# State updates of the SSM stage in front of the intra-chunk products instead of behind the scores

### What is the reference?

```python
zxbca = x @ W_in.T
x_t, z_t, b_t, c_t, a_log = split(zxbca)
decay = exp(-exp(a_log))
def step(states, inp):
    xt, bt, ct, dec = inp
    states = states * dec[:, :, None, None] + xt[..., None] * bt[:, :, None, :]
    yt = einsum('bhpn,bhn->bhp', states, ct) + xt * D
    return states, yt
y = y * silu(z_t)          # then a layer norm over 2048, gamma, beta, and @ W_out.T
```

### Which lines change?

On TensorE `unit_updates` of a half-unit leaves the place right behind the scores of the same half-unit (the end of the previous one's turn, and once before the loop) and stands in front of its `unit_intra`, behind the projections of x and B and the transposes of x of the next half-unit. On VectorE `unit_states(u)` is issued behind `b_weighted(u + 1)` instead of ahead of it; only the last half-unit of a batch row, which has no next one, keeps its place. Nothing else is changed: `unit_updates`, `unit_states` and their waits are the same.

```diff
@@ TensorE, ssm_unit
                         project_x(u + 1)
                         project_b(u + 1)
                         x_turn(u + 1)
+                    unit_updates(u)
                     unit_intra(u)
                     if not ahead:
                         project_z(u)
...
                     unit_from_states(u)
                     project_z(u)
                     unit_scores(u + 1)
-                    unit_updates(u + 1)
...
                 unit_scores(u)
-                unit_updates(u)
                 for u in range(2 * b * HP, 2 * (b + 1) * HP):
                     ssm_unit(u)
@@ VectorE, ssm_unit
                 def ssm_unit(u):
-                    unit_states(u)
                     if u == 2 * HP * (b + 1) - 1:
+                        unit_states(u)
                         return
                     b_weighted(u + 1)
+                    unit_states(u)
                     decay_scan(u + 1, 0)
                     decay_scan(u + 1, 1)
                     c_decayed(u + 1)
```

### What does the profiler show before the change?

How to read it: one execution, slowest core, us unless ns; L and a number is a source line. 1 busy time by engine, 2 the same in 40 slices (tenths; PEclk the granted TensorE clock), 3 DMA queues, 4 the chain that set the end, 5 groups by cost and what they waited for, 6 DMA issues and landing times.

```text
span 1709.6 us, 30300 instructions
## 1 busy us (share of the span) xinstructions
PE 1606.2 (94%) x11260; PEld 1345.0 (79%) x11260; DVE 1175.9 (69%) x2023; ACT 790.8 (46%) x1453; POOL 744.7 (44%) x580
## 2 busy tenths in 40 slices
PE   5998999899899999999969989998998999999988
PEld 4887777798788888787958867777977888888878
DVE  4335888675777788877852358886757777777767
ACT  5334555455344444444643345554553444444445
POOL 1455444452234444554514544444522344555535
PEclk9999999999999999999989999999999999999999
DMA  2333000000254433441023330100002543344400
GB/s 80 108 110 123 19 38 1 1 11 15 80 181 129 128 124 124 130 134 35 20 68 109 109 123 20 38 1 1 11 20 81 185 125 124 124 134 131 132 26 25
DMA packets 60064, 135.71 MB, mean 79 GB/s; under 512 B 8128, under 2 KB 12736, under 8 KB 59408
## 3 DMA queue, kind: packets, MB, share of 16 engines
q1 hardware_dynamic: 59920, 133.79, 24.2%
HBM read 130.81 MB, written 2.95 MB: 78 GB/s over the span
## 4 chain that ended last, share of the span: by engine, by line
PE 67%; DVE 11%; POOL 8%; issue 7%; ACT 5%; DMA 1%; SPq 0%; DVEq 0%; ACTq 0%; POOLq 0%
PE ps L596 31%; PE ps L657 5%; PE ps L978 4%; PE ps L1002 4%; PE ps L695 4%; PE ps L940 3%; POOL silu_g L486 3%; PE ps L1014 3%; POOL rb L499 2%; POOL fw_lo L468 2%; DVE hid L1463 2%; PE ps L633 2%; PE ps L989 2%; PE ps L835 2%; PE ps L816 2%
## 5 line engine op out<-in xcount | busy, mean ns | idle before, releaser
L596 PE MATMUL ps<-xnT_hi,w_in_hi 128*128 128x512 f32 x512 | 222.6, 435 | 0.0
L596 PE MATMUL ps<-xnT_lo,w_in_hi 128*128 128x512 f32 x512 | 203.6, 398 | 0.0
L596 PE MATMUL ps<-xnT_hi,w_in_lo 128*128 128x512 f32 x512 | 202.9, 396 | 0.0
L499 POOL TENSOR_TENSOR rb<-ra,rb 128x512 f32<-128x512 f32 x80 | 117.4, 1468 | 184.4 <-DVE rb L1700 184.1
L459 POOL TENSOR_TENSOR w_in_lo<-w_raw,w_in_hi 128x1024 fp32r<-128x1024 f32 x32 | 84.3, 2634 | 230.4 <-ACT w_in_hi L1060 230.4
L1825 DVE TENSOR_TENSOR_SCAN lmat<-dec,ident 128x512 f32<-128x512 f32 x128 | 160.5, 1294 | 0.0
L559 POOL TENSOR_TENSOR yt<-yg,sz 128x512 f32<-128x512 f32 x64 | 83.6, 1306 | 155.9 <-ACT sz L1381 148.9
L1463 DVE TENSOR_TENSOR hid<-ps,silu_g 128x512 f32<-128x512 f32 (+1 forms) x80 | 55.1, 688 | 140.0 <-POOL silu_g L486 105.2
L596 PE MATMUL ps<-xnT_hi,fw_hi 128*128 128x512 f32 x312 | 129.5, 415 | 20.5 <-issue 14.3
L468 POOL TENSOR_TENSOR fw_lo<-fw_raw,fw_hi 128x512 fp32r<-128x512 f32 (+1 forms) x56 | 60.7, 1087 | 173.6 <-ACT fw_hi L1090 115.4
L1847 DVE TENSOR_TENSOR mt<-ps,lmat 128x512 f32<-128x512 f32 x128 | 82.5, 686 | 65.0 <-PE ps L978 65.0
(11 more groups left out here) (202 smaller groups left out, 4665.9 us busy)
## 6 DMA issues: line engine op xcount, KB each, us to landing
dec<-dec_dram SPq DMA_DIRECT2D x64, 512.0 KB, 3.8
w_raw<-in_w_in SPq DMA_DIRECT2D x32, 512.0 KB, 4.8
wdec<-dec_dram SPq DMA_DIRECT2D x128, 128.0 KB, 3.8
pdec<-dec_dram SPq DMA_DIRECT2D x128, 128.0 KB, 3.7
fw_raw<-in_fw SPq DMA_DIRECT2D x40, 384.0 KB, 3.2
w_raw<-in_w_qkv SPq DMA_DIRECT2D x8, 768.0 KB, 4.1
comb<-comb_dram SPq DMA_DIRECT2D x8, 512.0 KB, 3.9
w_out<-in_w_o SPq DMA_DIRECT2D x2, 2048.0 KB, 11.8
```

The source lines that it names most:

```text
L499: nc.gpsimd.tensor_tensor(rb[:, k], ra[:, k], rb[:, k], ALU.add).then_inc(a_rot.sem, 1)
L596: mm = nc.tensor.matmul(out, left(l, k), right(r, k), start=(j == 0), stop=(j == len(steps) - 1))
```

### What were the times without the change?

| what | value |
| --- | --- |
| median of 3 runs | 1709.31 us (1706.76 to 1713.83) |
| span of the profiled execution | 1709.6 us |
| PE busy over the span | 1606.2 us (94%) |
| DVE, ACT, POOL busy | 69%, 46%, 44% |
| chain that ended last | PE 67%, DVE 11%, POOL 8%, issue 7%, ACT 5% |
| scores of one half-unit to the next (612.63 and 622.90 on the timeline) | 10.27 us |
| recurrence, 64x64, L1863 | 384 instructions, 279 ns each |
| wdec load, L438, two a half-unit | 128 KB each, 3.8 us to landing |
| w_raw load of W_in | 512 KB, 4.8 us to landing |

### Faster or slower?

Run time went up by 3.0%.

The changed kernel takes 1763.04 us (1754.59 to 1764.96, 4 runs), the kernel before 1708.74 us: a ratio of 1.0295, 95% interval 1.0271 to 1.0319. That is 54 us slower, and far outside the forecast range of 1698 to 1721. The profiled execution of the changed kernel, the shortest of its four, is 1752.8 us long, 43.2 us more than that of before.

A forecast was written before the change was run, and what follows sets the result against it. The prediction took TensorE to bound the kernel where the change acts. Its terms, minus 3 to 6 us for less changing over plus 0 to 6 us for late landings, gave 1708 us, between 1698 and 1721.

The forecast's parts named there:

- TensorE bounds the stage: Middle of the SSM stage: TensorE is the bound, busy 99.80 of 100 us, VectorE at 85.50; a half-unit takes 10.27 us.
- The failed step: VectorE's order: recurrence follows the weighting of B, decay scans end about 1.6 us later, at 622.9, loads still nearly in time.
- The loop: Scans, wdec load, weighting, recurrence: 10.1 us against 10.27, grows through slow landings, becomes the bound, 1732 us; slower by over 0.5%: 0.22.
- late landings: wdec load, ending near 627.8, just before the weighting wants it at 628.0: 0 to 6 us over the 64 half-units.
- The saving on TensorE: Updates and intra-chunk products, both with 64-column tiles, stand together: 0.05 to 0.1 us less changing over, 64 times, 3 to 6 us.
- Updates in front of the intra-chunk products, in time for the products from the states: Recurrence ends at 620.6 to 620.7, products from the states start at 620.73, asking one by one: no stall.

### Why was the prediction wrong?

**The main cause.** The change puts the recurrence (1.8 to 2.3 us on VectorE) ahead of the decay scans. They then start later, and run into GpSimd's 2.6 us subtraction that makes w_in_lo, the low part of the split W_in, once in two half-units: 21 of its 32 in the changed kernel's trace lengthen a scan. The two scans of such a half-unit take 4.46 us instead of 2.33. VectorE's order is also a loop in which no slack of this size is left: end of scans, load of wdec (which stands behind the scans in the queue), weighting of B, recurrence, next scans. One turn with lengthened scans is 12.40 us (5.0 until wdec is there and B is being weighted, 0.6, 2.3, then 4.5), the other 9.69 us. These two half-units thus need 22.1 us; TensorE needed 20.65 for two in the kernel before. Taken for all 32 pairs, 1.4 us each is 46 us, an estimate from one pair; the profiled executions differ by 43.2, the medians by 54. What shows the cause: with w_in_lo cut to 8 columns the changed kernel takes 1713.86 us instead of 1763.04, while the same cut in the kernel before changes nothing (1710.5 against 1710.84 us); and with the subtraction's signal given early but a subtraction of the same size kept in its place, the time stays at 1762.59 us.

**TensorE bounds the stage: right before, not after.** It was busy 99.80 us of 100 in the middle of the stage and fell to 94.84.

**The failed step: the scans only end later, and cost 2.3 us wherever they stand.** The prediction counted 2.3 us for the two scans, moved them by 1.6 us along VectorE's list and asked which semaphores would still be in time. It did not ask what the other engines do in the new place. The timeline of before had the answer: its w_in_lo started 0.1 us after the end of the scans in one half-unit (621.38 against 621.28 us) and 0.5 us ahead of it in another, so a shift of 1.6 us puts the scans on it:

```profile
618.95 2.33 DVE L1825 TENSOR_TENSOR_SCAN lmat<-dec,ident 128x512 f32<-128x512 f32 x2
```

```profile
621.38 2.39 POOL L459 TENSOR_TENSOR w_in_lo<-w_raw,w_in_hi 128x1024 fp32r<-128x1024 f32 x1 [6.63 <-ACT w_in_hi L1060]
```

That timeline had the price too: in 18 half-units the pair of scans took 2.95 us, its first scan having started while a GpSimd sum was under way. The Trainium skill, on the page "SBUF — State Buffer", section "Who interferes with whom", says that a VectorE instruction with two inputs in SBUF contends with a GpSimd instruction that reads SBUF, and that whichever starts first keeps the shared ports to its end. The trace agrees: the second scan, with dec and the identity as its inputs, ended 1.1 us after w_in_lo did, and took 3.24 us instead of 1.2. The runs show which two instructions get into each other's way; the ports themselves are not seen in a trace.

**The loop: seen, and given as the way to the other side, but with the wrong term growing.** The prediction put it at 10.1 us against a period of 10.27 and let it grow through slow landings, to 1732 us. The landing stayed at 3.8 us. Without the lengthened scans the loop has the size that was forecast: its two turns less 2.1 us come to 20.0 us, and the kernel with w_in_lo cut short runs at 1713.86 us. The forecast gave late landings of that load 0 to 6 us. With w_in_lo cut short they cost 9.6 us (1713.86 against 1704.26 us with the load asked for early as well): in that trace most half-units take 10.1 or 10.2 us from scores to scores, as TensorE does without the loop, and a few take up to 12.3. The term that was mis-sized is the scans: 4.5 us for a pair in 21 of the 64 half-units, not 2.3.

**Load and overlap each cost less alone than together.** With the wdec loads put ahead of the dec load the time is 1730.43 us: the load no longer closes the loop, but the lengthened scans delay the skip term, the copy of x behind it and TensorE's transposes, which waited 13.9 us for that copy. With both removed it is 1704.26 us. From there the late load alone costs 9.6 us, the lengthened scans alone 26.2 us, and both together 58.8 us (1763.04 us). The loss is therefore not a sum of two prices, but one loop with two parts, and to remove either shortens it.

**The saving on TensorE: there, and hidden.** Forecast were 3 to 6 us for updates and intra-chunk products side by side, and with the late load and the lengthened scans both removed the kernel is 6.5 us under the one before. The Trainium skill, on "TensorEngine Tiling (Array Packing)", section "Key Properties", states that changing the tiling mode drains TensorE; the trace agrees in that the pair takes 0.13 us less when both stand together, though it doesn't show the drain itself. VectorE's part of the change alone took 1768.3 us, 5 us more than the whole change; that is of the size of this saving, but no run shows that it is the same.

**Updates in front of the intra-chunk products, in time for the products from the states: nearly.** The forecast had no stall there. In the stretch from 505 to 800 us TensorE's weight loads waited 5.2 us for the states, in 21 waits of at most 0.3 us. With the late load and the lengthened scans both removed there was none in the same stretch.

### What carries over to other kernels?

When a change shifts an instruction in time, look at what every other engine does in its new place, not only at the semaphores: here a scan with two SBUF inputs that became due during a GpSimd subtraction took 3.24 us instead of 1.2. Add up each loop that goes through a load that is asked for late, and compare it with the period of the bounding engine for the longest durations that can occur in it, not the typical ones; here 0.2 us of slack for a half-unit met 2.1 us. A queue that waits in order makes an early-free buffer (wdec) as late as its neighbour (dec); to swap the two loads brought the changed kernel from 1763.04 to 1730.43 us, and is cheap to try first.

### What did the runs show that was not expected?

- The delay goes both ways. w_in_lo holds the second scan until it has ended (3.24 us instead of 1.2), and then the scan holds GpSimd's sum over y: 2.22 us instead of 1.28. Over the whole span that sum took 1284 ns in the mean before and 1592 ns after.
- The start decides, not the overlap. With w_in_lo beginning 0.5 us ahead of the end of the second scan (1412.08 against 1412.55), the pair of scans kept its 2.33 us, and w_in_lo took 2.66 us where one that began 0.1 us after the scans took 2.39.
- The change also took a conflict away. In the kernel before, a GpSimd sum lengthened 18 first scans to 1.83 us or more, at no cost in time: with w_in_lo cut short in that kernel those 18 were gone too, and the time stayed (1710.5 against 1710.84 us). In the changed kernel there is none of these.
- Waits of 133.0 us in total for one load were worth 9.6 us of time, and 111.3 us of waits for the same load came with 54 us. The total of a wait says nothing without the loop it lies in.
